# A software pipeline shortened by one step: features behind their inverse, feature network, post and stores a step sooner

### What is the reference?

```python
def ln(v, eps):                      # over the 128 channels
    return (v - mean(v)) / sqrt(var(v) + eps)

# 1. residual block: 1x1 conv 128->64, grouped 3x3 conv (32 groups), 1x1 conv 64->128, each with batch norm
h = relu(bn1(conv1(ln(x, 1e-6))))
h = relu(bn2(conv2(h)))
x = x + relu(bn3(conv3(h)) + ln(x, 1e-6))

# 2. per token t (128 channels of one pixel), on u = ln(t, 1e-5)
nib   = position of the first entry > 0.5 in each of three 16-channel windows of u[16:64]
add   = (u[0] > .5) & (u[1] > .5);  sub = (u[0] > .5) & ~(u[1] > .5) & (u[2] > .5)
feats = nibbles, u[45], u[46]
y     = 3-layer MLP of width 40 (two weight sets, picked by add / sub) for two positions
out   = u, plus 2 * one_hot(round(clip(y_lo))) at 32:48, the same for y_hi at 36:52, and a carry bit at 40
return t + out
```

### Which lines change?

On VectorE all seven parts of `features` of a group now stand directly behind the `inverse` that they need, in the same step; before, parts 0 to 2 stood at the end of that step and parts 3 to 6 in the next one, between the operations of the next inverse. The TensorE and ScalarE stages of the feature network, `post`, and the stores move one step sooner, and the loop is one step shorter. Post operations 5 to 8 stand together between `moments` and the reciprocal of `inverse`. The residual, which stood behind the inverse, now stands behind the features. The centred values `cen` are computed from the mean in the statistics instead of GpSimd's negated mean, so they no longer wait for GpSimd. On ScalarE `base_act` goes to the end of the step, on GpSimd `base_pool` stands in one place. `LAST_FREE`, the number of last groups that use freed PSUM banks, goes from 3 to 2.

```diff
@@ -76,12 +76,12 @@
 BASE_TILES, LAST_TILES, LAST = 1, 0, 4
 
 
-LAST_FREE = 3
+LAST_FREE = 2
 
 
 WARM = 6
 KEEP_WARM = 5
-STEPS = GROUPS + 12
+STEPS = GROUPS + 11
 
 
 FILLED, DRAINS = 6, 14
@@ -311,10 +311,10 @@
                     elif step < DRAINS:
                         at(step, GROUPS, load)
                         at(step - 4, GROUPS, copy_rows)
-                        at(step - 11, GROUPS, store)
+                        at(step - 10, GROUPS, store)
                     else:
                         at(step - 4, GROUPS, copy_rows)
-                        at(step - 11, GROUPS, store)
+                        at(step - 10, GROUPS, store)
                 for v in range(RING):
                     sp.wait_ge(out_stored[v], 16 * PAIRS)
 
@@ -478,7 +478,7 @@
                     if g >= 1:
                         pe.wait_ge(yt_ready, g)
 
-                    newest = min(g + 6, GROUPS - 1)
+                    newest = min(g + 5, GROUPS - 1)
                     if newest >= 0:
                         pe.wait_ge(win_ready, 2 * (newest + 1))
                     for c, b in ((0, 0), (0, 1), (2, 2), (1, 0), (1, 1)):
@@ -494,7 +494,7 @@
                     if g >= 1:
                         pe.wait_ge(post_steps, N_POST * (g - 1) + 1)
 
-                    t = min(g + 7, GROUPS - 1)
+                    t = min(g + 6, GROUPS - 1)
                     if t >= 0:
                         pe.wait_ge(zt_ready, t + 1)
                     nc.tensor.transpose(py, yt_sb[:], ident[0:NB * YROWS, 0:NB * YROWS]).then_inc(y_psum, 1)
@@ -511,37 +511,37 @@
                         at(step - 5, GROUPS, conv3)
                     elif step < DRAINS:
...
                     else:
-                        at(step - 8, GROUPS, features)
+                        at(step - 7, GROUPS, features)
                         at(step - 5, GROUPS, conv2, 0)
-                        at(step - 10, GROUPS, outputs)
-                        at(step - 9, GROUPS, layer1, 2)
-                        at(step - 8, GROUPS, layer0, 0)
+                        at(step - 9, GROUPS, outputs)
+                        at(step - 8, GROUPS, layer1, 2)
+                        at(step - 7, GROUPS, layer0, 0)
                         at(step - 5, GROUPS, conv2, 1)
                         at(step - 2, GROUPS, transpose)
                         at(step - 5, GROUPS, conv2, -1)
-                        at(step - 8, GROUPS, layer0, 1)
-                        at(step - 9, GROUPS, layer2)
-                        at(step - 8, GROUPS, layer1, 0)
+                        at(step - 7, GROUPS, layer0, 1)
+                        at(step - 8, GROUPS, layer2)
+                        at(step - 7, GROUPS, layer1, 0)
                         at(step - 5, GROUPS, conv3)
                         at(step - 2, GROUPS, conv1)
-                        at(step - 8, GROUPS, layer0, 2)
-                        at(step - 8, GROUPS, layer1, 1)
+                        at(step - 7, GROUPS, layer0, 2)
+                        at(step - 7, GROUPS, layer1, 1)
 
             @block.scalar
             def _(act):
@@ -663,38 +663,38 @@
                         at(step - 5, GROUPS, h2_out)
                     elif step < DRAINS:
...
                     else:
                         at(step - 3, GROUPS, win_out, 0)
-                        at(step - 8, GROUPS, base_act, 0)
-                        at(step - 8, GROUPS, base_act, 1)
-                        at(step - 9, GROUPS, h1_out, 0)
-                        at(step - 8, GROUPS, ft_out)
+                        at(step - 8, GROUPS, h1_out, 0)
+                        at(step - 7, GROUPS, ft_out)
                         at(step - 2, GROUPS, normalise_act, 0)
                         at(step - 2, GROUPS, normalise_act, 1)
-                        at(step - 9, GROUPS, h1_out, 1)
-                        at(step - 8, GROUPS, h0_out, 0)
+                        at(step - 8, GROUPS, h1_out, 1)
+                        at(step - 7, GROUPS, h0_out, 0)
                         at(step - 3, GROUPS, win_out, 1)
                         at(step - 5, GROUPS, h2_out)
                         at(step - 2, GROUPS, zt_out)
                         at(step - 1, GROUPS + BEHIND, roots)
-                        at(step - 8, GROUPS, h0_out, 1)
-                        at(step - 9, GROUPS, yt_out)
-                        at(step - 8, GROUPS, h0_out, 2)
+                        at(step - 7, GROUPS, h0_out, 1)
+                        at(step - 8, GROUPS, yt_out)
+                        at(step - 7, GROUPS, h0_out, 2)
+                        at(step - 7, GROUPS, base_act, 0)
+                        at(step - 7, GROUPS, base_act, 1)
 
             @block.gpsimd
             def _(pool):
@@ -766,14 +766,14 @@
                         at(step, GROUPS + BEHIND, scales)
                         at(step, GROUPS, normalise)
                     elif step < DRAINS:
-                        at(step - 8, GROUPS, base_pool, 1)
                         at(step, GROUPS + BEHIND, scales)
                         at(step, GROUPS, normalise)
-                        at(step - 7, GROUPS, base_pool, 0)
+                        at(step - 6, GROUPS, base_pool, 0)
+                        at(step - 6, GROUPS, base_pool, 1)
                     else:
-                        at(step - 8, GROUPS, base_pool, 1)
+                        at(step - 6, GROUPS, base_pool, 0)
+                        at(step - 6, GROUPS, base_pool, 1)
                         at(step, GROUPS + BEHIND, scales)
-                        at(step - 7, GROUPS, base_pool, 0)
 
             @block.vector
             def _(dve):
@@ -926,8 +926,7 @@
                     if part == 0:
                         dve.wait_ge(ln_steps, N_LN * (g + BEHIND + 1))
                         nc.vector.tensor_tensor(tvar[:], veps[:, w, NJ:], rs_sb[:, w, 0, NJ:], ALU.mult).then_inc(feat_steps, 1)
-                        dve.wait_ge(rs_steps, N_RS * (g + BEHIND + 1))
-                        nc.vector.tensor_tensor(cen[:], o_sb[:, v, :, 45:47], each(rs_sb[:, w, 3, NJ:], 2), ALU.add).then_inc(feat_steps, 1)
+                        nc.vector.scalar_tensor_tensor(cen[:], each(stats[:, w, 1, 0:NJ, 1], 2), -1.0, o_sb[:, v, :, 45:47], ALU.mult, ALU.add).then_inc(feat_steps, 1)
                     elif part == 1:
                         dve.wait_ge(feat_steps, k + 1)
                         nc.vector.scalar_tensor_tensor(thr[:], tvar[:], 0.5, stats[:, w, 1, 0:NJ, 1], ALU.mult, ALU.add).then_inc(feat_steps, 1)
@@ -1029,71 +1028,71 @@
                         if step == FILLED - 1:
                             at(step - 1, GROUPS, stats1, 0)
                     elif step < DRAINS:
-                        at(step - 12, GROUPS, post, 5)
+                        at(step - 11, GROUPS, post, 5)
                         at(step - 7, 1, split_layer0)
+                        at(step - 11, GROUPS, post, 6)
+                        at(step - 11, GROUPS, post, 7)
+                        at(step - 11, GROUPS, post, 8)
+                        at(step - 2, GROUPS, stats1, 1)
                         at(step - 3, GROUPS + BEHIND, inverse, 0)
-                        at(step - 12, GROUPS, post, 6)
-                        at(step - 2, GROUPS, stats1, 1)
+                        at(step - 2, GROUPS, stats1, 2)
                         at(step - 3, GROUPS + BEHIND, inverse, 1)
-                        at(step - 12, GROUPS, post, 7)
                         at(step - 3, GROUPS + BEHIND, inverse, 2)
-                        at(step - 9, GROUPS, features, 3)
                         at(step - 3, GROUPS + BEHIND, inverse, 3)
-                        at(step - 12, GROUPS, post, 8)
-                        at(step - 9, GROUPS, features, 4)
-                        at(step - 9, GROUPS, features, 5)
-                        at(step - 6, 1, split_conv3)
-                        at(step - 9, GROUPS, features, 6)
-                        at(step - 2, GROUPS, stats1, 2)
-                        at(step - 7, GROUPS, residual, 0)
-                        at(step - 2, GROUPS, stats1, 3)
-                        at(step - 7, GROUPS, residual, 1)
-                        at(step - 11, GROUPS, post, 0)
-                        at(step - 7, GROUPS, stats2, 0)
-                        at(step - 11, GROUPS, post, 1)
-                        at(step - 7, GROUPS, stats2, 1)
-                        at(step - 11, GROUPS, post, 2)
-                        at(step - 7, GROUPS, stats2, 2)
-                        at(step - 11, GROUPS, post, 3)
-                        at(step - 7, GROUPS, stats2, 3)
-                        at(step - 11, GROUPS, post, 4)
-                        at(step - 1, GROUPS, stats1, 0)
-                        at(step - 2, GROUPS + BEHIND, moments)
                         at(step - 8, GROUPS, features, 0)
                         at(step - 8, GROUPS, features, 1)
                         at(step - 8, GROUPS, features, 2)
```

(71 more changed lines are left out.)

### What did one profiled run look like?

The page is one execution under the profiler, slowest core; times in us unless marked ns, Lnnn a source line. Parts: engine busy times, 40 slices in busy tenths (PEclk is TensorE's granted clock), DMA queues, the critical chain, the costliest instruction groups (busy, mean ns, idle before and its releaser), DMA issues.

```text
span 177.9 us, 4385 instructions; the slowest of 8 cores (172.6 to 177.9 us)
## 1 busy us (share of the span) xinstructions
PE 158.3 (89%) x1410; PEld 90.8 (51%) x1410; DVE 146.4 (82%) x642; ACT 115.4 (65%) x237; POOL 95.8 (54%) x221
## 2 busy tenths in 40 slices
PE   7729879987999999999999999999999999869850
PEld 3224432543455564647555565654656575746620
DVE  0386596689798979797998989797899898999982
ACT  3035974558597969689596969767686546445620
POOL 8466542315414839093763919377455362729940
PEclk9975978999999999999999999999999999999996
DMA  4990472053132312225250312204031202022234
GB/s 107 255 298 15 75 231 57 2 156 126 33 95 67 109 46 60 89 107 156 103 161 0 125 36 102 53 4 158 2 125 28 107 4 103 0 107 103 103 128 184
DMA packets 6582, 16.98 MB, mean 95 GB/s; under 512 B 928, under 2 KB 2848, under 8 KB 6560
## 3 DMA queue, kind: packets, MB, share of 16 engines
q1 hardware_dynamic: 6416, 16.56, 29.6%
q10 hardware_dynamic: 144, 0.15, 0.5%
HBM read 7.13 MB, written 6.42 MB: 76 GB/s over the span
## 4 chain that ended last, share of the span: by engine, by line
PE 72%; DVE 10%; ACT 6%; issue 4%; DMA 3%; POOL 3%; DVEq 0%; POOLq 0%; ACTq 0%
PE p L398 21%; PE pm L469 15%; PE p L415 12%; PE pt L356 6%; PE p L373 6%; PE ph L455 5%; PE p L486 4%; DMA x_sb<-x_dram 3%; ACT h_sb L585 3%; POOL z_sb L760 2%; PE ph L432 1%; PE pt L500 1%; ACT zt_sb L559 1%; DVE o_sb L1011 1%; DVE stats L849 1%
## 5 line engine op out<-in xcount | busy, mean ns | idle before, releaser
L746 POOL TENSOR_SCALAR o_sb<-o_sb,rs_sb 128x128 f32<-128x128 f32 x88 | 47.0, 546 | 0.0
L729 POOL TENSOR_SCALAR rs_sb<-stats 128x14 f32<-128x14 f32 x19 | 4.5, 238 | 69.4 <-DVE rs_sb L896 69.4
L469 PE MATMUL pm<-h_sb,late_sb 123*126 123x256 f32 (+1 forms) x168 | 39.3, 357 | 1.7 <-ACT h_sb L639 1.2
L398 PE MATMUL p<-win,late_sb 128*32 128x448 f32 x336 | 39.4, 560 | 1.3 <-issue 1.3
L631 ACT ACTIVATE h_sb<-ph 123x512 f32<-123x512 f32 (+1 forms) x39 | 20.3, 520 | 18.4 <-PE ph L455 18.2
L760 POOL TENSOR_SCALAR z_sb<-x_sb,rs_sb 128x128 f32<-128x128 f32 x60 | 30.2, 516 | 2.7 <-POOL rs_sb L733 2.7
L469 PEld LDWEIGHTS pm<-h_sb,late_sb 123*126 123x126 f32 x168 | 26.3, 189 | 5.6 <-issue 1.7
L849 DVE BATCH_NORM_STATS2 stats<-x_sb 128x6 f32<-128x256 f32 x56 | 21.8, 411 | 5.8 <-DMA x_sb<-x_dram 5.6
L585 ACT ACTIVATE h_sb<-p,bn_bias,bn_scale 64x448 f32<-64x448 f32 x28 | 20.2, 721 | 9.7 <-PE p L398 9.1
L415 PE MATMUL p<-w_sb,h_sb 128*64 128x128 f32 x392 | 24.5, 276 | 1.0 <-ACT h_sb L585 0.9
L415 PEld LDWEIGHTS p<-w_sb,h_sb 128*64 128x64 f32 x392 | 21.1, 137 | 5.4 <-ACT h_sb L585 4.4
(11 more groups left out here) (93 smaller groups left out, 229.3 us busy)
## 6 DMA issues: line engine op xcount, KB each, us to landing
x_sb<-x_dram SPq DMA_DIRECT2D x14, 448.0 KB, 4.2
out_dram<-o_sb SPq DMA_DIRECT2D x14, 448.0 KB, 2.5
win<-win SPq DMA_DIRECT2D x24, 114.0 KB, 3.0
late_sb<-late_dram SPq DMA_DIRECT2D x1, 544.0 KB, 9.6
win<-win SPq DMA_DIRECT2D x4, 85.5 KB, 2.6
early_sb<-early_dram ACTq DMA_DIRECT2D x1, 145.0 KB, 6.2
```

The costliest lines, as they stand in the source:

```text
L398: last = nc.tensor.matmul(p2[32 * b:32 * b + 32, 0:NH].rearrange("p (k a) -> p k a", k=NK), v2_sb[:, h, dx + 1, HALF * o:HALF * o + HALF], ...
L469: last = nc.tensor.matmul(ph1[0:UNITS * U1, first:first + n], l1_sb[:, p], h0_sb[:, c, n * p:n * p + n], start=(p == 0), stop=(p == 1))
L746: last = nc.gpsimd.tensor_scalar(o_sb[:, v, j], o_sb[:, v, j], rs_sb[:, w, 2, NJ + j:NJ + j + 1], rs_sb[:, w, 1, NJ + j:NJ + j + 1], ALU.m ...
```

### What were the times without the change?

| | |
|---|---|
| time, median of 3 runs | 179.56 us (179.25 to 180.41) |
| profiled execution: its own time / span of its slowest core | 179.67 us / 177.9 us |
| spans of the 8 cores | 172.6 to 177.9 us |
| busy: TensorE (PE), VectorE (DVE), ScalarE (ACT), GpSimd (POOL) | 158.3, 146.4, 115.4, 95.8 us |
| chain of work that ended last | PE 72%, DVE 10%, ACT 6% |
| 130 to 140 us: busy PE, DVE | 10.0, 9.6 us |
| 150 to 160 us: busy PE, DVE | 8.0, 9.5 us |
| 160 to 170 us: busy PE, DVE | 8.6, 9.2 us |
| DVE idle ahead of the reciprocal, released by ScalarE's root | 15.4 us in 17 waits |

### Faster or slower?

Run time went up by 4.8%.

The changed kernel takes 187.82 us (median, 187.61 to 188.00), the kernel before 179.41 us over the same comparison: a ratio of 1.048, 95% interval 1.040 to 1.056. It is slower by 8.4 us. The profiled execution took 187.61 us; the span of its slowest core is 185.8 us against 177.9 us.

What follows compares the result with a forecast made beforehand. TensorE was taken to decide from about 47 us until the last group's third convolution. Network +3 us, tail -1 us and drain loop +3 us summed to 5 us, taken as 3.5 us: 183.0 us, range 179.4 to 186.5 us.

Steps and rivals of the forecast that it cites:

- one more group's feature network ahead of the last conv3: TensorE up to the last conv3: about 4 us more work, 1 us of it paid by fill idle time, so +3 us.
- a loop through VectorE in the drain: Drain: features end about 4 us after conv3's start, their transposes are due after about 3 us; three steps, +3 us.
- a shorter tail: Behind the last conv3: one VectorE chain of 11.5 us replaces 12.7 us up to the last features transposes, -1 us.
- idle time that was to take 2.5 us: Fill idle time was to pay 1 us; stalls partly falling into slack cut the sum from 5 to 3.5 us.
- The fill was to absorb 1 us of the extra network: TensorE between 40 and 55 us: 1.3 us idle, of which 1 us was counted to pay for the network.
- since the stalls may partly fall into slack: Reason given for taking 3.5 us instead of the summed 5 us.
- the second part: Tail from the last features transpose at 165.22 us to the end: 12.7 us, claimed to stay.

### Why was the prediction wrong in size?

The forecast was slower, by 3.5 us, with at most 186.5 us; it became 8.4 us slower (187.82 us). It named the sections in which the time moved and the reason in each: one more group's feature network ahead of the last conv3, a loop through VectorE in the drain, a shorter tail. What failed are sizes: idle time that was to take 2.5 us took nothing, the loop was counted in three steps and acted in five, and the tail gave back less.

- **The fill was to absorb 1 us of the extra network: it absorbed nothing.** The forecast put one more group's feature network, about 4 us, ahead of the last conv3, and let idle time of TensorE in the fill take 1 us of it. Steps 7 and 8 grew by 1.87 and 2.09 us, 4.0 us in all. From the first conv3 to the fifth TensorE did the 32 matmuls of one group's network more and was busy 33.92 us instead of 29.66 us; it idled 1.98 us, before 2.19 us. The waits only changed hands: before, TensorE waited for ScalarE and issue, now for VectorE's features (1.29 us at the first transposes).
- **The loop through VectorE was right, and sized too small.** The forecast gave 1 us to each of three drain steps and then cut the sum of 5 us to 3.5 us, "since the stalls may partly fall into slack". There was no slack. All five steps 14 to 18 lost 0.6 to 0.9 us, 4.2 us in all, with the same matmuls as before: TensorE idled 3.24 us there, before not at all. The reason is that features, their transposes, conv2, h2, root, inverse and the next features form a loop of 9.33 us, where a step took 8.46 us before. With the first third of conv2 moved ahead of the transposes the kernel took 185.13 us, 2.7 us less; from there VectorE's list alone, 8.86 us a step, sets the pace.
- **The tail was to give 1 us: it gave 0.6 us.** The way from the last conv3's start to the last features transposes shrank by 2.1 us, more than forecast. But the second part, which the forecast left at 12.7 us, grew to 14.2 us: TensorE had been busy 1.67 of 6 us, and the granted clock went to 0.50 between 172 and 174 us and 0.68 in the next two. With eight filler matmuls in that hole the clock stayed at 1.00 and the part took 12.7 us again (186.17 us in all). The Trainium skill, page "TensorE: Matmul & The Clock Gate", section "Part 1: The HAM clock gate", says that an idle array falls back to 1.2 GHz; this trace agrees, with 0.50 (1.2 of 2.4 GHz) behind the hole, in which TensorE did 1.67 us of work.

The measured 8.4 us thus have two main causes of about equal size: the feature network of one more group ahead of the last conv3, which no idle time pays for (4.0 us in the fill), and the loop of 9.33 us in the drain (4.2 us). The first is read from the trace alone; of the second, moving conv2 took back 2.7 us.

There is one thing that the forecast did not see: VectorE's new order costs nearly as much without the network's move. The kernel with that order alone, network, post and stores at their old steps, took 186.95 us, 8.2 us more than the kernel before in the same comparison. But its loss lies elsewhere: 2.7 us in the fill, 0.8 us in the drain, 4.4 us behind the last conv3's start. So the two costs do not add up, and subtracting one time from the other does not give the network's share.

With the network at its old steps the main cause is the place of the features. Whole and directly behind their inverse they stand ahead of the statistics and moments of the next group. With the post block and `cen` of the new order but the features in their old place the kernel took 181.16 us, so that place costs 5.8 us. It shows as late moments: ScalarE's list waits 3.61 us for them in front of its root, and with that last root behind the network's copies the kernel took 182.67 us instead of 186.95 us. Neither of two narrower reasons carries it: with the residual put back ahead of the features it took 187.83 us, with other operations set between the dependent ones 187.32 us. In both the features still precede the moments, which come later still (at 163 and 162 us; 161.5 us with the new order as it is).

What stays open: whether the fill could have absorbed a part of the network had the features come sooner there. No run moves the network without the features' new place, and the trials with the residual, with the order of the operations and with the post block were made with the network at its old steps; for the changed kernel their effect is not shown. Nor does a run separate the moves of `base_act` and `base_pool` and the smaller `LAST_FREE`.

### What carries over to other kernels?

Bringing a block of work nearer to its input, in an engine that runs its list in order, delays everything behind it: ask first what chain the displaced work feeds (here residual, moments, root, and the transposes of the next group). A pipeline of fewer steps has tighter loops: add up each loop through the engines and compare it with the length of the step, in the fill, the steady steps and the drain. Where the bounding engine is busy all the time, work moved ahead of its last big operation is paid in full unless a trace shows idle time that the moved work can fill: here 2 us of idle time stayed, and for 1.6 us of it TensorE waited for the moved work's own input. And the costs of two parts of a change do not add when both make the same engine wait: the new order alone cost 8.2 us, the whole change 8.4 us.

### What was not expected of the hardware?

TensorE's granted clock was 1.00 from 40 to 170 us, although the drain had five waits of 0.4 to 0.7 us; ahead of the last matmul it fell only behind the stretch with 1.67 of 6 us busy, to 0.50 in 172 to 174 us.

On VectorE, small operations that depend on each other start 0.21 us apart (the parts of inverse in the changed kernel: 150.04, 150.25, 150.46 us), independent ones 0.08 to 0.09 us apart though each is recorded with 0.17 us or so (in the kernel before 151.32, 151.40, 151.48 us). Two lines of the changed kernel, then two of the kernel before:

```profile
150.04 0.17 DVE L886 SCALAR_TENSOR_TENSOR half_sq<-inv 128x14 f32<-128x14 f32 x1
150.25 0.17 DVE L889 TENSOR_TENSOR near_one<-half_sq,veps 128x14 f32<-128x14 f32 x1
```

```profile
151.32 0.17 DVE L886 SCALAR_TENSOR_TENSOR half_sq<-inv 128x14 f32<-128x14 f32 x1
151.40 0.17 DVE L964 TENSOR_SCALAR some<-best 128x21 f32<-128x21 f32 x1
```

The Trainium skill, page "VectorE: DVE Perf Modes", section "The DRAIN you can't avoid", says that the next operation does not start until the pipeline is empty, and adds that one which is not held starts earlier. For independent neighbours this trace shows the earlier start, 0.08 us behind an operation of 0.17 us. In VectorE's list the order of small operations is worth a part of a step: with the network at its old steps the new order took 8.84 us a step, and the same operations in mixed order kept to TensorE's 8.45 us.
